# A decoder layer on one core: the residual kept in a ring of four buffers, the loop unrolled by four

## The chip, the cores and the metric

The kernel runs on one core of one Trainium2 chip. The metric is the time of one execution on the device, in microseconds. Five engines work side by side: TensorE (PE in the profile, with its weight loads as PEld), VectorE (DVE), ScalarE (ACT), GpSimd (POOL) and SyncE (SP). They share nothing but memory and semaphores, and here every DMA is issued by SyncE, in the order of its program.

## The reference

The input `x` is 16 batches of 256 tokens by 256 channels. Each batch goes through three residual blocks, each behind a layer norm without scale or shift:

```python
x = x + self_attention(layernorm(x), Wq, Wk, Wv)                 # softmax over axis 1, one head
x = x + cross_attention(layernorm(x), ctx, Wq, bq, Wk, bk, Wv, bv, Wo, bo)   # 16 heads of 16
x = x + channel_mix(layernorm(x), W_r, W_k, W_v, mu_r, mu_k)     # sigmoid gate * relu(k)^2 W_v
```

All is float32. The piece that matters here is the second residual: the result of the first block, called `x1` in the kernel, is needed again much later, when the cross attention's output projection is there: `x2 = x1 + bo + concat @ Wo`.

## The kernel before

Every batch is one [128 x 2 x 256] tile, tokens on partitions. Products are made of three float32r products each (high times high, high times low, low times high), so most results are split into a high part (ScalarE) and a low part (VectorE or GpSimd). The work of one batch is a long chain: self attention (`hT, gT, v, t, pT, out`), the cross attention's keys and queries (`kT, vx, h2T, qT`), which SyncE stacks by DMA into `KX` and `QX` (`k_stack`, `q_stack`, L485, six DMAs of each per batch), 16 products for the row maxima (`max0` to `max15`, L988, each reduced by VectorE at L1167), 16 heads of scores with their exponentials (L1000, L782), the weighted sums (`weigh`, L1015), a round trip of the result through DRAM to divide by the denominators (`o_write, den_read, rec_write, val_read, rec_read`), and the tail (`proj, h3T, gate, key, value`).

The batches are pipelined by hand. Each engine has one written order of pieces, in three parts: FILL for the beginning, ORDER for the steady state, and DRAIN for the end. In ORDER a piece is written with its age: in step s, `q_stack0@2` works on batch s-2. The steps 8 to 15 are a loop in the program (`run`, L401): a `Fori` of four iterations, each with two steps written out, so that buffers that alternate by batch parity are fixed at compile time. Semaphore counts that depend on the batch are computed in registers. No engine leaves its written order: an instruction that waits holds up everything behind it on its engine.

The residual takes this way. GpSimd adds the bias `bo` to `x1` and writes `x1b[n]`, with n the parity of the batch (`res_bias@2`, L649). The sum is used two steps later by VectorE (`projected@4`, `take_proj`, L1177). As two buffers are not enough for that distance, SyncE copies the tile in between, from SBUF to SBUF, into one of two more buffers, `x1b_late[n]` (`res_late@3`, `move_residual`, L505): it waits for the sum and for the projection two batches earlier. In SyncE's ORDER the copy stands behind `rows@3 q_zero@2 rec_read1@4` and right ahead of `q_stack0@2 q_stack1@2 store@5`. GpSimd's next write to the same `x1b[n]` waits for the copy (L652), and VectorE's `projected` waits for it too (L1179). There are 16 copies: five in FILL, eight in the loop, three in DRAIN.

The first product of the maxima, `max0`, waits for all six `QX` DMAs of its batch (L979).

Of the kernel before, what the change touches and what calls it, by code (L numbers as in the profile page):

```python
# [54 lines left out]
        fetch5.0 load_c.1 fetch8.0 fetch13.0 load_c.2 load_c.3 fetch11.0 fetch9.0 pad0.0 fetch12.0 k_stack1.0  # L55
        load_x.2 q_zero.0 k_stack0.0 q_stack0.0 q_stack1.0 pad1.0 k_stack0.1 q_zero.1 load_x.3 res_late.0
        k_stack1.1 rows.0 q_stack1.1 q_stack0.1 o_write0.0 den_read0.0 k_stack0.2 q_zero.2 o_write1.0
        rec_write0.0 k_stack1.2 den_read1.0 val_read1.0 val_read0.0 rec_write1.0 rec_read0.0 rows.1 load_x.4
        load_c.4 rec_read1.0 q_stack1.2 q_stack0.2 o_write0.1 res_late.1 load_c.5 den_read0.1 k_stack0.3
        o_write1.1 q_zero.3 k_stack1.3 den_read1.1 rec_write0.1 val_read1.1 val_read0.1 rec_write1.1 rec_read0.1  # L60
        load_x.5 rows.2 rec_read1.1 q_stack0.3 q_stack1.3 o_write0.2 load_c.6 store.0 res_late.2 den_read0.2
        rec_write0.2 val_read0.2 o_write1.2 load_x.6 k_stack1.4 den_read1.2 rec_read0.2 val_read1.2 rec_write1.2
        k_stack0.4 q_zero.4 rec_read1.2 rows.3 q_stack1.4 q_stack0.4 store.1 o_write0.3 den_read0.3 k_stack0.5
        o_write1.3 rec_write0.3 k_stack1.5 den_read1.3 rec_read0.3 val_read0.3 res_late.3 rec_write1.3
        res_late.4 rows.4 load_x.7 val_read1.3 rec_read1.3 q_stack1.5 q_stack0.5 q_zero.5 store.2""",
    "gpsimd": """
# [86 lines left out]
        load_c@1 o_write0@4 load_x@0 den_read0@4 val_read0@4 o_write1@4 k_stack1@2 rec_write0@4 den_read1@4  # L153
        k_stack0@2 rec_write1@4 rec_read0@4 val_read1@4 rows@3 q_zero@2 rec_read1@4 res_late@3 q_stack0@2
        q_stack1@2 store@5""",
# [21 lines left out]
DRAIN = {  # L177
    "sync": """
        res_late.13 load_c.15 o_write0.12 den_read0.12 k_stack1.14 o_write1.12 k_stack0.14 q_zero.14
        rec_write0.12 den_read1.12 val_read1.12 rec_write1.12 val_read0.12 rec_read0.12 rows.13 rec_read1.12  # L180
        q_stack0.14 q_stack1.14 store.11 o_write0.13 res_late.14 den_read0.13 val_read0.13 k_stack0.15
        o_write1.13 k_stack1.15 rec_write0.13 den_read1.13 rec_write1.13 rec_read0.13 val_read1.13 rows.14
        rec_read1.13 q_stack1.15 q_stack0.15 q_zero.15 o_write0.14 den_read0.14 o_write1.14 val_read0.14
        rec_write0.14 store.12 den_read1.14 rec_read0.14 val_read1.14 rec_write1.14 rows.15 rec_read1.14
        store.13 o_write0.15 den_read0.15 val_read0.15 o_write1.15 rec_write0.15 den_read1.15 res_late.15
        val_read1.15 rec_write1.15 rec_read0.15 rec_read1.15 store.14 store.15""",
# [54 lines left out]
def decoder(nc, x, ctx_in, w_query, w_key, w_value, wq, bq, wk, bk, wv, bv, wo, bo, w_r, w_k, w_v, mu_r, mu_k, out):  # L241
    es = ExitStack()
    with es:
# [35 lines left out]
        x1 = sb("x1", [P, NT, D])  # L279
        x1b = [sb(f"x1b{n}", [P, NT, D]) for n in range(2)]  # L280
        x1b_late = [sb(f"x1b_late{n}", [P, NT, D]) for n in range(2)]
        KS, QS = sb("KS", [P, ND, 2, T], F32R), sb("QS", [P, ND, 2, T], F32R)
# [57 lines left out]
        nmax_ready, nmax_scaled, rden_ready = sem("nmax_ready"), sem("nmax_scaled"), sem("rden_ready")  # L340
        x1b_ready, late_moved = sem("x1b_ready"), sems("late_moved")
        k_stacked, q_stacked, q_cleared = sem("k_stacked"), sem("q_stacked"), sems("q_cleared")
# [58 lines left out]
        def run(eng, engine, piece):  # L401

            for name, k, b in pieces_of(FILL[engine]):
                piece(name, k, b, b % 2, b // 2)
            with eng.Fori(0, len(LOOP) // 2) as again:
                for odd in range(2):
                    for name, k, age in pieces_of(ORDER[engine]):
                        n = (odd - age) % 2
                        piece(name, k, again * 2 + (LOOP.start + odd - age), n, again + (LOOP.start + odd - age - n) // 2)
            for name, k, b in pieces_of(DRAIN[engine]):  # L410
                piece(name, k, b, b % 2, b // 2)

# [4 lines left out]
        def _(sp):  # L417
# [86 lines left out]

            def move_residual(b, n):  # L505

                ready, used = counts(b + 1, tail_uses("proj", b - 2))
                sp.wait_ge(x1b_ready, ready)
                if some(used):
                    sp.wait_ge(tail_taken, used)  # L510
                sp.dma_start(x1b_late[n][:, :, :], x1b[n][:, :, :]).then_inc(late_moved[n], 16)

            def maxima_to_rows(b, n):
# [51 lines left out]

            def piece(name, k, b, n, pair):
                if name == "fetch":
                    fetch(FETCH[k])
                elif name == "load_x":
                    load_x(b, n)  # L570
                elif name == "load_c":
                    load_c(b, n)
                elif name == "pad":
                    minus_rows(k)
                elif name == "k_stack":
                    stack(b, n, KX[n], KS, k, (0, 1, 0), "kT", k_stacked)
                elif name == "q_stack":
                    stack(b, n, QX[n], QS, k, (0, 0, 1), "qT", q_stacked)
                elif name == "q_zero":
                    clear_row(b, n)  # L580
                elif name == "res_late":
                    move_residual(b, n)
                elif name == "rows":
                    maxima_to_rows(b, n)
                elif name == "o_write":
                    write_out(b, k)
                elif name == "den_read":
                    read_denominators(b, k)
                elif name == "val_read":
                    read_values(b, k)  # L590
                elif name == "rec_write":
                    write_reciprocals(b, k)
                elif name == "rec_read":
                    read_reciprocals(b, k)
                elif name == "store":
                    store(b)
# [12 lines left out]
        def _(pool):  # L609
# [38 lines left out]

            def residual_bias(b, n, pair):  # L649
                pool.wait_ge(emptied("out", b), uses("out", b))  # L650
                if some(16 * pair):
                    pool.wait_ge(late_moved[n], 16 * pair)  # L652
                pool.tensor_tensor(x1b[n][:, :, :], x1[:, :, :], bo_r[:, :].unsqueeze(1).to_broadcast([P, NT, D]),
                                   ALU.add).then_inc(x1b_ready, 1)
# [41 lines left out]

            def piece(name, k, b, n, pair):
                if name == "pad":
# [5 lines left out]
                elif name == "values":  # L704
                    if first(b):
                        pool.wait_ge(loaded["small"], 16 * 6)
                    values(b, n)
                elif name == "res_bias":
                    residual_bias(b, n, pair)
                elif name == "divide":  # L710
                    divide(b, k)
                elif name == "cat_lo":
                    divide_low(b, k)
                elif name == "step":
                    token_step(b)
                elif name == "mix_lo":
                    mix_low(b, k)
                elif name == "act_sq":
                    key_square(b)
                elif name == "act_lo":  # L720
                    key_low(b)
                elif name == "last_sum":
                    last_sum(b)
# [5 lines left out]
        def _(act_e):  # L729
# [89 lines left out]

            def piece(name, k, b, n, pair):  # L820
                if name == "prepare":
# [56 lines left out]
        def _(pe):  # L878
# [179 lines left out]

            def piece(name, k, b, n, pair):
                if name == "warm":  # L1060
# [20 lines left out]
        def _(dve):  # L1081
# [94 lines left out]

            def take_proj(b, n, pair):  # L1177
                dve.wait_ge(tail_filled, tail_uses("proj", b))
                dve.wait_ge(late_moved[n], 16 * (pair + 1))  # L1179
                if some(b):  # L1180
                    dve.wait_ge(y_ready, b)
                dve.tensor_tensor(x2[:, :, :], tailb[:, :].rearrange("p (a n) -> p a n", a=NT), x1b_late[n][:, :, :],  # L1182
                                  ALU.add).then_inc(tail_taken, 1)
                dve.wait_ge(tail_taken, tail_uses("proj", b))
# [19 lines left out]

            def piece(name, k, b, n, pair):
                rows_of = {1: xin[n], 2: x1, 3: x2}
# [39 lines left out]
                elif name == "projected":  # L1246
                    take_proj(b, n, pair)
                elif name == "mix":
# [29 lines left out]
```

## Time and profile before

| | us |
|---|---|
| median of 3 runs (lowest, highest) | 623.43 (622.5, 627.03) |
| the profiled execution, its own time | 623.23 |
| its span, first to last instruction | 621.4 |
| TensorE busy | 540.1 (87%) |
| VectorE busy | 432.7 (70%) |
| ScalarE busy | 338.4 (54%) |
| GpSimd busy | 276.9 (45%) |
| share of the 16 DMA engines | 48.1% |

The span is 1.8 us shorter than the execution's own time. The mean granted TensorE clock is 0.973 of full speed. One step of the steady state takes some 34 us. Busy shares are means over filling, steady state and draining, so they do not say alone which wait ends last in a step; the chain of waits and the timelines do.

### The profile page before, as it was taken

Reading aid. Unit: us, or ns where it says so; the run is one execution under the profiler, and the core shown is the slowest. Engines: PE = TensorE matmul, PEld = TensorE weight load, DVE = VectorE, ACT = ScalarE, POOL = GpSimd, SP = SyncE. Lnnn points to the kernel's source line nnn. Section 1 sums busy time; section 2 is a strip of 40 time slices with the busy share of each in tenths; the row PEclk is TensorE's granted clock in tenths of the full one; section 3 lists DMA queues with packets and bytes.
Section 4 is the critical chain, followed back from the end, with each engine's and each line's share of the span. In section 5 each row is a group of like instructions: output and inputs, shape, how many; then the busy total and the mean of one; then the engine's idle time right before and its main releaser. Section 6 shows DMA issues by size and latency. Waiting matters only on the chain.

```text
span 621.4 us, 13545 instructions
## 1 busy us (share of the span) xinstructions
PE 540.1 (87%) x4327; PEld 448.2 (72%) x4327; DVE 432.7 (70%) x923; ACT 338.4 (54%) x684; POOL 276.9 (45%) x320
## 2 busy tenths in 40 slices
PE   6498997989899789989897979899888989898996
PEld 6485756777777668776876868687767678666785
DVE  4178594878877586959688787869596987763320
ACT  3250555648484656656483838465564738464511
POOL 5036114345444436354453636363644554435353
PEclk9699999999999998989899999989999999999999
DMA  4546536362736446472636556563727454532300
GB/s 121 111 86 113 68 89 111 80 128 73 149 60 161 74 113 121 100 134 69 127 60 129 102 105 127 94 121 86 125 73 133 99 110 88 115 58 65 98 25 18
DMA packets 74473, 60.88 MB, mean 98 GB/s; under 512 B 16032, under 2 KB 72384, under 8 KB 74432
## 3 DMA queue, kind: packets, MB, share of 16 engines
q1 hardware_dynamic: 74432, 60.36, 48.1%
q8 instruction: 23, 0.38, 0.3%
q14 instruction: 18, 0.15, 0.1%
HBM read 17.57 MB, written 12.85 MB: 49 GB/s over the span
## 4 chain that ended last, share of the span: by engine, by line
PE 37%; DMA 19%; DVE 16%; SPq 12%; issue 9%; POOL 4%; ACT 3%; DVEq 0%; POOLq 0%; ACTq 0%
PE work L883 9%; PE tailb L883 8%; DMA hden<-o_dram 8%; PE score L1000 6%; DVE mx L1167 6%; PE outb L1015 4%; SPq L485 4%; PE max L988 4%; DVE act L1193 3%; DMA QX<-QS 2%; PE work L891 2%; DMA OR<-r_dram 2%; DMA o_dram<-OU 2%; DMA cin<-in_ctx 2%; DVE h L1115 2%
## 5 line engine op out<-in xcount | busy, mean ns | idle before, releaser
L1167 DVE TENSOR_REDUCE mx<-max 128x2 f32<-128x512 f32 x256 | 166.2, 679 | 11.6 <-PE max L988 9.4
L782 ACT ACTIVATE E<-score 128x512 f32<-128x512 f32 x256 | 145.2, 597 | 31.0 <-PE score L1000 27.8
L988 PE MATMUL max<-KX,QX 128*128 128x512 f32 x256 | 105.3, 445 | 16.3 <-DVE mx L1167 9.0
L1000 PE MATMUL score<-QX,KX 128*128 128x256 f32 x512 | 96.5, 292 | 8.4 <-ACT E L782 5.6
L1000 PEld LDWEIGHTS score<-QX,KX 128*128 128x128 f32 x512 | 77.7, 190 | 21.6 <-ACT E L782 12.8
L988 PEld LDWEIGHTS max<-KX,QX 128*128 128x128 f32 x256 | 45.9, 189 | 46.6 <-DVE mx L1167 32.4
L1015 PE MATMUL outb<-E,VX 128*32 128x256 f32 x1024 | 67.0, 388 | 0.0
L664 POOL TENSOR_TENSOR OD<-OD,OR 128x256 f32<-128x256 f32 x32 | 23.6, 737 | 65.8 <-DMA OR<-r_dram 51.9
L685 POOL TENSOR_TENSOR step<-act 128x512 f32<-128x512 f32 x16 | 16.7, 1042 | 63.2 <-ACT act L814 63.2
L1015 PEld LDWEIGHTS outb<-E,VX 128*32 128x32 f32 x1024 | 27.8, 110 | 23.2 <-issue 5.2
L1115 DVE SCALAR_TENSOR_TENSOR h<-x,mv,rs 128x256 f32<-128x256 f32 x64 | 39.6, 659 | 5.1 <-POOL rs L633 4.8
L638 POOL TENSOR_TENSOR V<-v_full,V 128x512 fp32r<-128x512 f32 x16 | 20.5, 1283 | 34.6 <-ACT V L768 34.6
L678 POOL TENSOR_TENSOR XR<-mixr,XR 128x512 fp32r<-128x512 f32 x16 | 21.4, 1339 | 31.8 <-ACT XR L805 31.8
L673 POOL TENSOR_TENSOR step<-h3T 128x512 f32<-128x512 f32 x16 | 16.7, 1042 | 42.3 <-ACT h3T L800 42.3
L633 POOL TENSOR_TENSOR rs<-ve,half 128x2 f32<-128x2 f32 x48 | 33.4, 696 | 3.8
L883 PE MATMUL tailb<-w_wvf,KA 128*128 128x256 f32 x192 | 30.8, 317 | 2.4 <-POOL KA L690 2.4
L1137 DVE TENSOR_REDUCE nmax<-work 128x2 f32<-128x512 f32 x15 | 10.4, 692 | 31.9 <-PE work L883 31.9
L1182 DVE TENSOR_TENSOR x<-tailb,x1b_late 128x512 f32<-128x512 f32 x16 | 11.1, 692 | 30.4 <-PE tailb L883 30.4
L631 POOL TENSOR_TENSOR ve<-mv,eps 128x2 f32<-128x2 f32 x48 | 9.4, 196 | 49.9 <-DVE mv L1108 49.7
L883 PEld LDWEIGHTS tailb<-w_wvf,KA 128*128 128x128 f32 x192 | 27.9, 220 | 3.2 <-issue 3.2
L1201 DVE SCALAR_TENSOR_TENSOR ff<-gate,tailb 128x512 f32<-128x512 f32 x16 | 11.0, 685 | 27.1 <-PE tailb L883 26.8
L678 POOL TENSOR_TENSOR XK<-act,XK 128x512 fp32r<-128x512 f32 x16 | 20.5, 1280 | 19.4 <-ACT XK L805 19.4
(159 smaller groups left out, 1195.0 us busy)
## 6 DMA issues: line engine op xcount, KB each, us to landing
KX<-KS SPq DMA_DIRECT2D x96, 128.0 KB, 4.1
QX<-QS SPq DMA_DIRECT2D x96, 128.0 KB, 4.6
o_dram<-OU SPq DMA_DIRECT2D x32, 256.0 KB, 2.2
xin<-in_x SPq DMA_DIRECT2D x16, 256.0 KB, 2.8
x1b_late<-x1b SPq DMA_DIRECT2D x16, 256.0 KB, 3.2
OD<-o_dram SPq DMA_DIRECT2D x32, 128.0 KB
OR<-r_dram SPq DMA_DIRECT2D x32, 128.0 KB
out<-ff SPq DMA_DIRECT2D x16, 256.0 KB, 4.5
```

What stands on the lines that cost most here:

```text
L485: sp.dma_start(dst[row:row + DK, heads, :].bitcast(F32), parts[:, par, part, :].bitcast(F32)).then_inc(done, 16)
L633: pool.tensor_tensor(ln["rs"][:, :], ln["ve"][:, :], half[:, :], ALU.pow).then_inc(ln["s_rs"], 1)
L638: pool.tensor_tensor(parts[:, 1, :, :], full[:, :, :], parts[:, 0, :, :].bitcast(F32), ALU.subtract).then_inc(done, 1)
L664: pool.tensor_tensor(OD[:, t, :], OD[:, t, :], OR[:, t, :], ALU.mult).then_inc(cat_ready[t], 1)
L678: pool.tensor_tensor(parts[:, 1, :, :], full[:, :, :], parts[:, 0, :, :].bitcast(F32), ALU.subtract).then_inc(mix_lo[n], 1)
L782: act_e.activation(E[:, h % PB, :], scoreb[h % 2][:, :], ACT.Exp, scale=HEAD_SCALE).then_inc(exp_done, 1)
L883: ins = pe.matmul(dst, lhs[:, a, k, cols_l], rhs[:, b, k, cols_r], start=(k == 0 and i == 0), stop=(k == tiles - 1 and i == 2))
L988: ins = pe.matmul(max_bank(name)[:, :], QX[n][:, i, tile(t)], KX[n][:, i:H:HB, :], start=True, stop=True)
L1000: ins = pe.matmul(scoreb[h % 2][:, T * t:T * (t + 1)], KX[n][:, h, tile(t)], QX[n][:, h % HB, :], start=True, stop=True)
L1015: ins = pe.matmul(outb[VW * j:VW * (j + 1), T * (g % 2):T * (g % 2 + 1)], VX[n][:, t, h, :], E[:, h % PB, T * t:T * (t + 1)], start=(t == ...
L1115: ins = dve.scalar_tensor_tensor(out=ln["h"][:, t, :], in0=src[:, t, :], scalar=ln["mv"][:, t, 0:1], in1=ln["rs"][:, t:t + 1].to_broadcast ...
L1167: dve.tensor_reduce(mx[:, t, i:H:HB], max_bank(name)[:, :].rearrange("p (h k) -> p h k", h=2), AX.X, ALU.max).then_inc(max_taken, 1)
```

## The change

The DMA copy, its two target buffers and its semaphore are taken out. `x1b` becomes a ring of four buffers, chosen by the batch number modulo four. VectorE reads the residual straight from the ring and waits for GpSimd's sum (`x1b_ready`); GpSimd, ahead of writing a buffer again, waits until the projection four batches earlier has been taken. As the buffer now depends on the batch modulo four, the loop body has four steps written out, and the loop has two iterations in place of four. The 16 `res_late` pieces are deleted from SyncE's order; no other piece is moved.

```diff
 ORDER "sync":
-        k_stack0@2 rec_write1@4 rec_read0@4 val_read1@4 rows@3 q_zero@2 rec_read1@4 res_late@3 q_stack0@2
+        k_stack0@2 rec_write1@4 rec_read0@4 val_read1@4 rows@3 q_zero@2 rec_read1@4 q_stack0@2
         q_stack1@2 store@5
...
-        x1b = [sb(f"x1b{n}", [P, NT, D]) for n in range(2)]
-        x1b_late = [sb(f"x1b_late{n}", [P, NT, D]) for n in range(2)]
+        x1b = [sb(f"x1b{n}", [P, NT, D]) for n in range(4)]
...
-                piece(name, k, b, b % 2, b // 2)
-            with eng.Fori(0, len(LOOP) // 2) as again:
-                for odd in range(2):
+                piece(name, k, b, b % 2, b // 2, b % 4)
+            with eng.Fori(0, len(LOOP) // 4) as again:
+                for step_no in range(4):
                     for name, k, age in pieces_of(ORDER[engine]):
-                        n = (odd - age) % 2
-                        piece(name, k, again * 2 + (LOOP.start + odd - age), n, again + (LOOP.start + odd - age - n) // 2)
+                        n, late = (step_no - age) % 2, LOOP.start + step_no - age
+                        piece(name, k, again * 4 + late, n, again * 2 + (late - n) // 2, (step_no - age) % 4)
...
-            def move_residual(b, n):
-
-                ready, used = counts(b + 1, tail_uses("proj", b - 2))
-                sp.wait_ge(x1b_ready, ready)
-                if some(used):
-                    sp.wait_ge(tail_taken, used)
-                sp.dma_start(x1b_late[n][:, :, :], x1b[n][:, :, :]).then_inc(late_moved[n], 16)
...
-            def residual_bias(b, n, pair):
+            def residual_bias(b, quarter):
                 pool.wait_ge(emptied("out", b), uses("out", b))
-                if some(16 * pair):
-                    pool.wait_ge(late_moved[n], 16 * pair)
-                pool.tensor_tensor(x1b[n][:, :, :], x1[:, :, :], ...
+                if some(tail_uses("proj", b - 4)):
+                    pool.wait_ge(tail_taken, tail_uses("proj", b - 4))
+                pool.tensor_tensor(x1b[quarter][:, :, :], x1[:, :, :], ...
...
-            def take_proj(b, n, pair):
+            def take_proj(b, quarter):
                 dve.wait_ge(tail_filled, tail_uses("proj", b))
-                dve.wait_ge(late_moved[n], 16 * (pair + 1))
+                dve.wait_ge(x1b_ready, b + 1)
...
-                dve.tensor_tensor(x2[:, :, :], tailb[:, :].rearrange("p (a n) -> p a n", a=NT), x1b_late[n][:, :, :],
+                dve.tensor_tensor(x2[:, :, :], tailb[:, :].rearrange("p (a n) -> p a n", a=NT), x1b[quarter][:, :, :],
```

## Rows read from the trace of the kernel before

**Rows 1.** Page: busy time, share, instructions of TensorE; then shares of the ending chain.

```profile
PE 540.1 (87%) x4327; PEld 448.2 (72%) x4327; DVE 432.7 (70%) x923; ACT 338.4 (54%) x684; POOL 276.9 (45%) x320
PE 37%; DMA 19%; DVE 16%; SPq 12%; issue 9%; POOL 4%; ACT 3%; DVEq 0%; POOLq 0%; ACTq 0%
```

**Rows 2.** Chain that ended last, 373 to 383 us: start, us, what.

```profile
373.00 0.63 SPq L558
...
373.93 0.54 SPq L511
...
374.71 0.61 SPq L485
...
378.02 4.80 DMA QX<-QS
```

**Rows 3.** TensorE's timeline, four `max0`: start, us, instruction [idle before, releaser].

```profile
349.52 0.50 PE L988 MATMUL max<-KX,QX 128*128 128x512 f32 x1 [0.49 <-DMA QX<-QS]
...
383.14 0.50 PE L988 MATMUL max<-KX,QX 128*128 128x512 f32 x1 [0.65 <-DMA QX<-QS]
...
452.34 0.49 PE L988 MATMUL max<-KX,QX 128*128 128x512 f32 x1 [0.95 <-DMA QX<-QS]
...
486.51 0.50 PE L988 MATMUL max<-KX,QX 128*128 128x512 f32 x1 [1.19 <-DMA QX<-QS]
```

**Rows 4.** Instructions on `x1b_late` and `x1b`: ns min/median/max, first and last start.

```profile
L511 SPq DMA_DIRECT2D x1b_late<-x1b x16: 517/540/564, 58.6 to 585.4; - x16
L1182 DVE TENSOR_TENSOR x<-tailb,x1b_late x16: 691/692/694, 107.9 to 598.3; 128x512 f32<-128x512 f32 x16
...
L653 POOL TENSOR_TENSOR x1b<-x,bo_r x16: 1267/1289/1292, 43.6 to 562.0; 128x512 f32<-128x512 f32 x16
```

**Rows 5.** Timeline, batch 1: the six `QX` stacks issued by SyncE, then `max0`.

```profile
68.25 3.82 SPq L485 DMA_DIRECT2D QX<-QS  x6
...
76.74 0.47 PE L988 MATMUL max<-KX,QX 128*128 128x512 f32 x1 [0.23 <-issue]
```

**Rows 6.** DMA queues, 251 to 320 us: packets, MB, share of 16 engines.

```profile
q8 instruction: 4, 0.07, 0.5%
q14 instruction: 5, 0.04, 0.2%
```

**Rows 7.** DMA queues, 330 to 530 us: the only queue listed.

```profile
q1 hardware_dynamic: 25483, 21.16, 54.3%
```

**Rows 8.** DMA queues, 528 to 621 us, instruction queue.

```profile
q8 instruction: 5, 0.08, 0.4%
```

**Rows 9.** The loop's branch (L405): ns min/median/max, first and last start.

```profile
L405 DVEq COMPARE_BRANCH  x4: 50/60/67, 291.7 to 497.4; - x4
L405 PEldq COMPARE_BRANCH  x4: 76/216/251, 320.5 to 524.2; - x4
```

**Rows 10.** Stretches: us, busy (x instructions) of PE, PEld, DVE, ACT, POOL; PEclk; DMA.

```profile
290.00:324.00 34.00, 30.34 (x240) 25.78 (x236) 26.39 (x56) 19.77 (x42) 16.62 (x19) 0.95 0.52 107
320.50:388.10 67.60, 59.73 (x506) 50.01 (x505) 54.27 (x115) 41.41 (x85) 33.20 (x38) 1.00 0.53 106
```

**Rows 11.** Timelines of DVE, ACT and POOL around the branches at 360.5, 391.0, 349.8 us.

```profile
360.77 0.24 DVE L1108 BATCH_NORM_AGGREGATE mv<-st 128x2 f32<-128x6 f32 x2
360.96 1.29 DVE L1167 TENSOR_REDUCE mx<-max 128x2 f32<-128x512 f32 x2
...
390.94 1.10 ACT L782 ACTIVATE E<-score 128x512 f32<-128x512 f32 x2 [0.59 <-PE score L1000]
...
353.46 1.04 POOL L673 TENSOR_TENSOR step<-h3T 128x512 f32<-128x512 f32 x1 [2.41 <-ACT h3T L800]
```

**Rows 12.** SyncE's waits: us in total, times, longest.

```profile
SPq L525 <- ACT OU L789: 127.8, 25, 13.8
```

**Rows 13.** DMA issues: KB each, median us to landing.

```profile
r_dram<-hrec SPq DMA_DIRECT2D x32, 8.0 KB, 2.3
```

**Rows 14.** Chain that ended last, 325 to 400 us: start, us, what.

```profile
330.83 4.57 DMA hden<-o_dram
```

More of the change, by code:

```diff
@@ L55 @@
         fetch5.0 load_c.1 fetch8.0 fetch13.0 load_c.2 load_c.3 fetch11.0 fetch9.0 pad0.0 fetch12.0 k_stack1.0
-        load_x.2 q_zero.0 k_stack0.0 q_stack0.0 q_stack1.0 pad1.0 k_stack0.1 q_zero.1 load_x.3 res_late.0
+        load_x.2 q_zero.0 k_stack0.0 q_stack0.0 q_stack1.0 pad1.0 k_stack0.1 q_zero.1 load_x.3
         k_stack1.1 rows.0 q_stack1.1 q_stack0.1 o_write0.0 den_read0.0 k_stack0.2 q_zero.2 o_write1.0
         rec_write0.0 k_stack1.2 den_read1.0 val_read1.0 val_read0.0 rec_write1.0 rec_read0.0 rows.1 load_x.4
-        load_c.4 rec_read1.0 q_stack1.2 q_stack0.2 o_write0.1 res_late.1 load_c.5 den_read0.1 k_stack0.3
+        load_c.4 rec_read1.0 q_stack1.2 q_stack0.2 o_write0.1 load_c.5 den_read0.1 k_stack0.3
         o_write1.1 q_zero.3 k_stack1.3 den_read1.1 rec_write0.1 val_read1.1 val_read0.1 rec_write1.1 rec_read0.1
-        load_x.5 rows.2 rec_read1.1 q_stack0.3 q_stack1.3 o_write0.2 load_c.6 store.0 res_late.2 den_read0.2
+        load_x.5 rows.2 rec_read1.1 q_stack0.3 q_stack1.3 o_write0.2 load_c.6 store.0 den_read0.2
         rec_write0.2 val_read0.2 o_write1.2 load_x.6 k_stack1.4 den_read1.2 rec_read0.2 val_read1.2 rec_write1.2
         k_stack0.4 q_zero.4 rec_read1.2 rows.3 q_stack1.4 q_stack0.4 store.1 o_write0.3 den_read0.3 k_stack0.5
-        o_write1.3 rec_write0.3 k_stack1.5 den_read1.3 rec_read0.3 val_read0.3 res_late.3 rec_write1.3
-        res_late.4 rows.4 load_x.7 val_read1.3 rec_read1.3 q_stack1.5 q_stack0.5 q_zero.5 store.2""",
+        o_write1.3 rec_write0.3 k_stack1.5 den_read1.3 rec_read0.3 val_read0.3 rec_write1.3 rows.4 load_x.7 val_read1.3 rec_read1.3 q_stack1.5 q_stack0.5 q_zero.5 store.2""",
     "gpsimd": """
@@ L177 @@
 DRAIN = {
-    "sync": """
-        res_late.13 load_c.15 o_write0.12 den_read0.12 k_stack1.14 o_write1.12 k_stack0.14 q_zero.14
+    "sync": """ load_c.15 o_write0.12 den_read0.12 k_stack1.14 o_write1.12 k_stack0.14 q_zero.14
         rec_write0.12 den_read1.12 val_read1.12 rec_write1.12 val_read0.12 rec_read0.12 rows.13 rec_read1.12
-        q_stack0.14 q_stack1.14 store.11 o_write0.13 res_late.14 den_read0.13 val_read0.13 k_stack0.15
+        q_stack0.14 q_stack1.14 store.11 o_write0.13 den_read0.13 val_read0.13 k_stack0.15
         o_write1.13 k_stack1.15 rec_write0.13 den_read1.13 rec_write1.13 rec_read0.13 val_read1.13 rows.14
@@ L184 @@
         rec_write0.14 store.12 den_read1.14 rec_read0.14 val_read1.14 rec_write1.14 rows.15 rec_read1.14
-        store.13 o_write0.15 den_read0.15 val_read0.15 o_write1.15 rec_write0.15 den_read1.15 res_late.15
+        store.13 o_write0.15 den_read0.15 val_read0.15 o_write1.15 rec_write0.15 den_read1.15
         val_read1.15 rec_write1.15 rec_read0.15 rec_read1.15 store.14 store.15""",
@@ L340, in decoder @@
         nmax_ready, nmax_scaled, rden_ready = sem("nmax_ready"), sem("nmax_scaled"), sem("rden_ready")
-        x1b_ready, late_moved = sem("x1b_ready"), sems("late_moved")
+        x1b_ready = sem("x1b_ready")
         k_stacked, q_stacked, q_cleared = sem("k_stacked"), sem("q_stacked"), sems("q_cleared")
@@ L403, in run @@
             for name, k, b in pieces_of(FILL[engine]):
-                piece(name, k, b, b % 2, b // 2)
-            with eng.Fori(0, len(LOOP) // 2) as again:
-                for odd in range(2):
+                piece(name, k, b, b % 2, b // 2, b % 4)
+            with eng.Fori(0, len(LOOP) // 4) as again:
+                for step_no in range(4):
                     for name, k, age in pieces_of(ORDER[engine]):
-                        n = (odd - age) % 2
-                        piece(name, k, again * 2 + (LOOP.start + odd - age), n, again + (LOOP.start + odd - age - n) // 2)
+                        n, late = (step_no - age) % 2, LOOP.start + step_no - age
+                        piece(name, k, again * 4 + late, n, again * 2 + (late - n) // 2, (step_no - age) % 4)
             for name, k, b in pieces_of(DRAIN[engine]):
-                piece(name, k, b, b % 2, b // 2)
+                piece(name, k, b, b % 2, b // 2, b % 4)
         block = es.enter_context(nc.Block())
@@ L564, in store, with piece @@
                 sp.dma_start(out_b, ff[:, :, :]).then_inc(stored, 16)
-            def piece(name, k, b, n, pair):
+            def piece(name, k, b, n, pair, quarter):
                 if name == "fetch":
@@ L580, in piece @@
                     clear_row(b, n)
-                elif name == "res_late":
-                    move_residual(b, n)
                 elif name == "rows":
@@ L647, in values @@
                                    ALU.add).then_inc(values_ready, 1)
-            def residual_bias(b, n, pair):
+            def residual_bias(b, quarter):
                 pool.wait_ge(emptied("out", b), uses("out", b))
-                if some(16 * pair):
-                    pool.wait_ge(late_moved[n], 16 * pair)
-                pool.tensor_tensor(x1b[n][:, :, :], x1[:, :, :], bo_r[:, :].unsqueeze(1).to_broadcast([P, NT, D]),
+                if some(tail_uses("proj", b - 4)):
+                    pool.wait_ge(tail_taken, tail_uses("proj", b - 4))
+                pool.tensor_tensor(x1b[quarter][:, :, :], x1[:, :, :], bo_r[:, :].unsqueeze(1).to_broadcast([P, NT, D]),
                                    ALU.add).then_inc(x1b_ready, 1)
@@ L695, in last_sum, with piece @@
                 pool.tensor_tensor(ff[:, :, :], x2[:, :, :], ff[:, :, :], ALU.add).then_inc(y_ready, 1)
-            def piece(name, k, b, n, pair):
+            def piece(name, k, b, n, pair, quarter):
                 if name == "pad":
@@ L708, in piece @@
                 elif name == "res_bias":
-                    residual_bias(b, n, pair)
+                    residual_bias(b, quarter)
                 elif name == "divide":
@@ L818, in key_high, with piece @@
                 act_e.activation(KA[:, 0, :, :], act[:, :, :], ACT.Square).then_inc(act_hi, 1)
-            def piece(name, k, b, n, pair):
+            def piece(name, k, b, n, pair, quarter):
                 if name == "prepare":
@@ L1057, in spin, with piece @@
                     pe.matmul(maxb[0][:, 0:P], ident[:, :], ident[:, :], start=True, stop=True)
-            def piece(name, k, b, n, pair):
+            def piece(name, k, b, n, pair, quarter):
                 if name == "warm":
@@ L1203, in gated, with piece @@
                     .then_inc(tail_taken, 1)
-            def piece(name, k, b, n, pair):
+            def piece(name, k, b, n, pair, quarter):
                 rows_of = {1: xin[n], 2: x1, 3: x2}
@@ L1246, in piece @@
                 elif name == "projected":
-                    take_proj(b, n, pair)
+                    take_proj(b, quarter)
                 elif name == "mix":
```

## The prediction

> **What bounds the kernel now.** I read the page first. TensorE is busy 87% of the span, but it holds only 37% of the chain that ended last; DMA holds 19% and SyncE's queue 12% [rows 1]. So the steady state is no plain TensorE bound: every step has a stretch in which the end hangs on what SyncE issues one after another. Next I read the chain inside one step. From 373.00 us it runs down SyncE's list without a pause: the read of the reciprocals (L558), the residual's copy (L511), the six stacks into QX (L485), the landing of the last of them, and then max0 [rows 2]. The copy is on the chain though nobody needs its data: the stacks are queued behind it on the same engine.
>
> The last view decides what this is worth: does TensorE really wait for QX at max0? It does for the four batches that start at 349.5, 383.1, 452.3 and 486.5 us, for 0.49, 0.65, 0.95 and 1.19 us [rows 3]. For the other four batches of the loop, and all others, the timeline has no wait for these stacks: TensorE comes to max0 when they have landed.
>
> **The copy, removed.** The copy starts at 373.93 and the first stack at 374.71: 0.78 us for the issue, the register moves and the waits behind it [rows 2]. The issue alone is 0.54 us, the same for all 16 [rows 4]. Without it the stacks are issued 0.78 us earlier.
>
> Would they also land faster, with 256 KB less in the DMA engines ahead of them? The nearest row is batch 1, whose stacks have no copy ahead of them: from the first issue to max0 76.74 - 68.25 = 8.49 us [rows 5]. In the step above, with the copy ahead, it is 383.14 - 374.71 = 8.43 us [rows 2, 3]. So the copy's bytes cost the stacks nothing that shows; I take 0 for this.
>
> The gain is in each batch the lesser of 0.78 and the wait at max0: 0.49 + 0.65 + 0.78 + 0.78 = **2.7 us**. It carries over: the next round trip through DRAM starts from a VectorE instruction that follows max0, so a step that begins earlier passes this on. Bounds: 0 if TensorE is held by something else right behind max0; 3.3 us, the sum of the four waits, if the landing is quicker too.
>
> In FILL and DRAIN the copy costs nothing today: there it stands ahead of waits that are longer, and SyncE waits 127.8 us in all for one thing, ScalarE's copy of the attention output [rows 12]. If that cover were gone, eight copies by 0.78 us, 6 us, could be gained there; no wait at max0 backs that.
>
> **The waits, exchanged.** VectorE's wait at the projection is for GpSimd's sum now. First to first and last to last, the sum starts 64 and 36 us ahead of its use [rows 4], so it is long there; GpSimd's wait is for a projection two steps back. The instructions are the same in number and size. I cost both at 0; the cover is over 30 us.
>
> **The loop, unrolled by four.** Two effects. First, taken branches fall from three to one on each engine. On TensorE the branch takes 216 ns (median) and at the exit, not taken, 76 ns [rows 9]: two branches by 0.14 us, **0.3 us** gained on TensorE; those of the others I count as hidden (0 to 0.6 us, two by 0.3, if VectorE's are not).
>
> Second, code. In the loop's first pass on TensorE, 251 to 320 us, the instruction queues bring 4 packets (0.07 MB) and 5 packets (0.04 MB) [rows 6]; between 330 and 530 us, in the later passes, no instruction queue is listed at all [rows 7]; behind the loop the packets come again [rows 8]. So the two-step bodies are kept and repeated without a fetch, and code outside is brought in as it is reached. A body of four steps is twice that: on TensorE about 0.14 MB. Whether that is still kept, no row shows. If not, the one branch back, taken after step 11, lands on code that has to be fetched. I take this as the likelier, for the reason given against rival 1.
>
> What such a fetch costs is not in the trace. From below: 0, if it is brought ahead. The nearest rows: a small DMA of 8 KB lands 2.3 us after its issue [rows 13], and the same size behind other traffic 4.57 us [rows 14], the upper bound. The instruction queues are listed apart from the data's [rows 6], with few packets, so I take 2.3 us each.
> - TensorE, at 388.1 us, the end of two steps from the branch at 320.5 [rows 9, 10]: no row shows work that covers it, so all **2.3 us** count.
> - VectorE, at 360.5: its last instructions ahead of the branch end at 361.0, and the maximum behind it starts at once [rows 11] and feeds TensorE and the next round trip: 2.3 - 0.5 = **1.8 us**.
> - ScalarE, at 391.0: two exponentials run until 392.0 around its branch [rows 11], so some 1.0 us is covered: **1.3 us**; TensorE's weighted sums wait for the second.
> - GpSimd, at 349.8, idles 2.4 us ahead of its next late piece anyway [rows 11]; SyncE waits long for ScalarE in each step [rows 12]. 0 each; if that cover were short, up to 2.3 each.
>
> **Sum.** 2.3 + 1.8 + 1.3 - 2.7 - 0.3 = +2.4 us. The profiled execution took 623.23 us (span 621.4 and 1.8 around it), 0.2 under the median of 623.43, so I add to the former: **625.6 us**.
>
> **Rivals.**
> 1. *The longer bodies are still kept.* For it: today's bodies repeat without a single fetch [rows 7], so there is some room. Against: packets already come piece by piece as the code advances [rows 6, 8], which does not look like a store with much to spare. Time: 623.23 - 2.7 - 0.3 = 620.2 us.
> 2. *Fetches are dear (slower).* The place is the one branch back on TensorE, VectorE and ScalarE; the price is 4.57 us each, less the covered 0.5 and 1.0: 12.2 us. TensorE, stopped that long, may then be granted the lower of its clock's two levels (1.2 for 2.4 GHz) for a while: a step at a mean of 0.95 in place of 1.00 loses 0.05 x 34 = 1.7 us [rows 10]. 623.23 + 12.2 + 1.7 - 3.0 = 634.1 us. It decides from about 3.7 us a fetch (9.6 - 3.0 is over 6.2).
> 3. *The copy was worth more.* SyncE's chain gives 0.78 us in each of the loop's eight steps, the bodies are kept: 6.2 + 0.3, 616.7 us. Against: four of the eight show no wait at max0.
>
> That the change doesn't do what it says can be left out: the DMA is deleted from the written order.
>
> **Chances.** Forecast 0.52, rival 1 0.30, rival 2 0.13, rival 3 0.05. The forecast's own range is 622 to 630 (gain 0 to 3.3, fetches of 1.3 to 3.7 us). The range for 8 in 10 takes in rival 1 with its bounds and the forecast, and leaves out rival 3 and most of rival 2: 618.5 to 631. About 1%, 6.2 us, is what a measurement of this kernel can tell from no change. Faster by more: rival 3, 0.05. Slower by more: rival 2 and the forecast's upper edge, 0.14. Within: 0.81.
>
> **What would show it.** In the changed profile: SyncE's first stack some 0.2 us behind the end of L558's issue; the waits of max0 for QX down to 0.6 us in all; no 256 KB copy in the issues. For the fetches: instruction packets in mid loop, some 68 us after each engine's first pass, and an idle stretch of about 2 us right behind the taken branch on TensorE near 388, VectorE near 360 and ScalarE near 391. If no instruction packet moves there, rival 1 holds; if the idle stretches are over 3.7 us, rival 2; if the steps shorten by 0.8 us without waits at max0, rival 3. The forecast is wrong in kind if VectorE waits at the projection for GpSimd's sum.

## The result: one per cent slower, by code that has to be fetched again

The changed kernel took 629.7 us (median of 4 runs, 627.0 to 631.6), the kernel before beside it 623.0 us. The ratio is 1.0098, with a 95% interval of 1.0056 to 1.0140. In a second session, 12 runs beside 29 of the kernel before, it was 1.0051 (1.0016 to 1.0085), 625.2 against 621.9 us. The change makes the kernel slower by 3 to 7 us, and both parts that the prediction saw are in the trace.

First the part that was meant. The page of the changed kernel, busy time and shares of the ending chain:

```profile
PE 548.3 (87%) x4327; PEld 454.8 (72%) x4327; DVE 433.2 (69%) x923; ACT 338.8 (54%) x684; POOL 276.4 (44%) x320
PE 42%; DVE 19%; DMA 14%; issue 10%; SPq 7%; POOL 4%; ACT 3%; DVEq 0%; POOLq 0%; ACTq 0%
```

TensorE's waits in the changed kernel (waiter, line, releaser: us in total, times, longest):

```profile
PE score L987 <- issue: 3.5, 1, 3.5
...
PE max L975 <- DMA QX<-QS: 0.7, 1, 0.7
```

SyncE's share of the chain fell from 12% to 7%, DMA's from 19% to 14% [rows 1]. Of the four waits of max0 for the stacks [rows 3] one is left, 0.7 us. SyncE's timeline shows why: the stacks follow the reciprocals' read (L547) directly, with 0.25 us between the end of one and the start of the other, where the copy stood before [rows 2].

```profile
374.41 0.63 SPq L547 DMA_DIRECT2D OR<-r_dram  x1
375.29 3.89 SPq L482 DMA_DIRECT2D QX<-QS  x6
```

Then the other part. The DMA queues of the changed kernel between 330 and 530 us (packets, MB, share); in the kernel before no instruction queue was listed in this stretch [rows 7]:

```profile
q8 instruction: 15, 0.25, 0.5%
q14 instruction: 12, 0.10, 0.2%
```

Between 389.7 and 393.7 us, while TensorE stands at its branch, this is all that the DMA queues move, one packet:

```profile
q8 instruction: 1, 0.02, 1.4%
```

The gaps of VectorE (from 359.1 us) and ScalarE (from 397.4 us) hold one packet of q14 each, beside other traffic.

And TensorE's, VectorE's and ScalarE's timelines where each reaches the loop's one branch back (start, length, instruction, idle before):

```profile
389.74 0.40 PE L987 MATMUL score<-QX,KX 128*128 128x256 f32 x2
393.59 0.79 PE L987 MATMUL score<-QX,KX 128*128 128x256 f32 x2 [3.46 <-issue]
...
359.39 0.23 DVE L1095 BATCH_NORM_AGGREGATE mv<-st 128x2 f32<-128x6 f32 x2
362.44 1.29 DVE L1154 TENSOR_REDUCE mx<-max 128x2 f32<-128x512 f32 x2 [2.81 <-issue]
...
397.29 0.60 ACT L769 ACTIVATE E<-score 128x512 f32<-128x512 f32 x1 [2.28 <-PE score L987]
400.09 0.60 ACT L769 ACTIVATE E<-score 128x512 f32<-128x512 f32 x1 [2.20 <-issue]
```

"issue" as the releaser means that the engine waited for nothing that the profile shows. Before, the same places had no gap: on VectorE the maximum began as the aggregation ended [rows 11], and TensorE went on behind its branch at 388.1 us:

```profile
388.21 0.79 PE L1000 MATMUL score<-QX,KX 128*128 128x256 f32 x4
```

The branch itself, and the instruction that begins each of the two passes, FUSED_REGOPS (ns min/median/max, first and last start). The first of an engine's two branches is taken, and the last FUSED_REGOPS follows it:

```profile
L402 SPq FUSED_REGOPS  x2: 174/178/183, 209.4 to 343.9; - x2
L402 DVEq FUSED_REGOPS  x2: 85/85/85, 224.3 to 362.3; - x2
...
L402 SPq COMPARE_BRANCH  x2: 40/50/59, 343.5 to 486.7; - x2
...
L402 DVEq COMPARE_BRANCH  x2: 55/59/63, 359.1 to 502.6; - x2
L402 PEldq COMPARE_BRANCH  x2: 79/1905/3731, 389.7 to 529.4; - x2
```

TensorE's branch takes 3,731 ns where it took 251 at most [rows 9]. VectorE's is short (63 ns at most), but its next instruction starts 3.2 us after the branch; SyncE's, whose four steps are 275 records of the trace where VectorE's are 380, starts 0.4 us after it. What this does to the steps is read from max0 of four batches:

```profile
347.60 0.50 PE L975 MATMUL max<-KX,QX 128*128 128x512 f32 x1
...
384.13 0.50 PE L975 MATMUL max<-KX,QX 128*128 128x512 f32 x1
...
423.31 0.49 PE L975 MATMUL max<-KX,QX 128*128 128x512 f32 x1 [0.73 <-DMA QX<-QS]
...
457.51 0.50 PE L975 MATMUL max<-KX,QX 128*128 128x512 f32 x1
```

The step with VectorE's gap takes 36.5 us where it took 33.6 [rows 3], the two with TensorE's and ScalarE's 73.4 where they took 69.2 [rows 3]: 7 us in three steps. The clock has a part in the second number. Stretches of the changed kernel (us, busy per engine, granted clock, DMA):

```profile
389.70:393.10 3.40, 0.44 (x3) 0.19 (x2) 3.40 (x6) 1.70 (x3) 1.38 (x1) 0.99 0.02 5
393.10:396.50 3.40, 2.91 (x12) 2.82 (x13) 0.03 (x1) 0.60 (x1) 0.00 (x0) 0.50 0.02 5
```

TensorE stands for 3.4 us and is then granted half its clock, 1.2 in place of 2.4 GHz, for the next 3.4 us. One more thing must be kept apart: the page's row of the clock

```profile
PEclk9698898999999799999899989999899999989999
```

shows 0.7 in the 14th slice (from 205 us), ahead of the loop, where no engine has branched. It does not come from the long loop: the kernel without the copy and with loops of two steps (below) shows 0.7 in the same slice, and a second profile of the changed kernel shows 0.9. It may be a reason why this profile (span 629.8) is at the slow end.

### The profile page after: what moved, and what is told of

It reads as the page before. It is cut to its first block, busy times and chain, and to the rows that moved or that the text cites. A ratio compares the mean times of both kernels' runs of the same rounds, so it can differ in the third digit from the quotient of the medians.

```text
span 629.8 us, 13439 instructions
## 1 busy us (share of the span) xinstructions
PE 548.3 (87%) x4327; PEld 454.8 (72%) x4327; DVE 433.2 (69%) x923; ACT 338.8 (54%) x684; POOL 276.4 (44%) x320
## 4 chain that ended last, share of the span: by engine, by line
PE 42%; DVE 19%; DMA 14%; issue 10%; SPq 7%; POOL 4%; ACT 3%; DVEq 0%; POOLq 0%; ACTq 0%
PE work L870 11%; PE tailb L870 10%; DVE mx L1154 7%; PE score L987 7%; DMA hden<-o_dram 5%; PE max L975 4%; PE outb L1002 4%; SPq L482 3%; DVE act L1180 2%; DMA o_dram<-OU 2%; PE work L878 2%; DMA OR<-r_dram 2%; DVE h L1102 2%; DVE st L1086 2%; DMA cin<-in_ctx 2%
## 5 line engine op out<-in xcount | busy, mean ns | idle before, releaser
L769 ACT ACTIVATE E<-score 128x512 f32<-128x512 f32 x256 | 145.5, 597 | 36.8 <-PE score L987 30.8
L975 PE MATMUL max<-KX,QX 128*128 128x512 f32 x256 | 107.5, 453 | 14.1 <-DVE mx L1154 9.6
L1169 DVE TENSOR_TENSOR x<-tailb,x1b 128x512 f32<-128x512 f32 x16 | 11.1, 692 | 33.5 <-PE tailb L870 33.5
L870 PE MATMUL tailb<-w_wo,catT 128*128 128x256 f32 x192 | 28.2, 301 | 0.7 <-POOL catT L655 0.7
```

Of the source, the lines that this page charges most:

```text
L769: act_e.activation(E[:, h % PB, :], scoreb[h % 2][:, :], ACT.Exp, scale=HEAD_SCALE).then_inc(exp_done, 1)
L870: ins = pe.matmul(dst, lhs[:, a, k, cols_l], rhs[:, b, k, cols_r], start=(k == 0 and i == 0), stop=(k == tiles - 1 and i == 2))
L975: ins = pe.matmul(max_bank(name)[:, :], QX[n][:, i, tile(t)], KX[n][:, i:H:HB, :], start=True, stop=True)
```

## The experiments

Two questions: does the code explain the loss, and if so, on which engine; and what is the copy worth by itself. All kernels were timed in five rounds beside the kernel before. The loop's number of steps was made a choice per engine, as no engine but VectorE and GpSimd indexes the ring, with 8 meaning that the steps are written out without a loop:

```diff
-            with eng.Fori(0, len(LOOP) // 4) as again:
-                for step_no in range(4):
+            steps = STEPS[engine]
+            if steps == len(LOOP):
+                for s in LOOP:
+                    for name, k, age in pieces_of(ORDER[engine]):
+                        b = s - age
+                        piece(name, k, b, b % 2, b // 2, b % 4)
+            else:
+                with eng.Fori(0, len(LOOP) // steps) as again:
+                    for step_no in range(steps):
...
```

**The long loop alone, with the copy** (the kernel before with 4 steps on every engine):

> The kernel before with its copy of the residual and its two buffers, only the loop written out four steps at a time on every engine. Theory (code fetch): the time lost comes from the one branch back, which lands on code no longer kept, on TensorE, VectorE and ScalarE; the idle stretches of the changed kernel there are 3.5, 2.8 and 2.2 us, so this kernel is slower than before by 6 to 9 us, 629 to 632, and its trace shows instruction packets between 330 and 520 us. Rival (the ring): the loss comes from reading the ring directly or from stacks that start earlier; then the long loop alone changes nothing, 622 to 624.

Measured: 629.3 us, ratio 1.0111 (1.0058 to 1.0163), 6 runs. TensorE's and VectorE's waits:

```profile
PE max L996 <- DMA QX<-QS: 4.5, 5, 1.0
PE max L996 <- issue: 4.2, 4, 1.8
PE score L1008 <- issue: 3.4, 1, 3.4
...
DVE mx L1175 <- issue: 2.8, 1, 2.8
```

The loss is there without the ring, with the same two gaps, and the waits for the stacks are still there too. The rival (the ring) falls.

**The ring without a branch to lost code** (VectorE 8, GpSimd 4, the others 2):

> The changed kernel (ring of four, no copy), but only GpSimd keeps a loop of four steps; SyncE, ScalarE and TensorE, whose pieces do not index the ring, have the loop of two steps again, and VectorE has the eight steps written out with no loop. No engine branches back to code that is not kept. Theory (code fetch): no idle stretch at a branch, and the copy's removal shows alone: 623 - 2.7 - 0.2 = 620, 618 to 621. Rival (the ring): as slow as the changed kernel, 628 to 631.

Measured: 621.0 us, 0.9970 (0.9934 to 1.0006). TensorE's branch is as before the change:

```profile
L410 PEldq COMPARE_BRANCH  x4: 76/216/246, 318.0 to 522.5; - x4
```

So the ring loses nothing. Whether it gains, the interval does not say.

**No loop, with the copy** (8 on every engine):

> The kernel before with its copy, the eight steps of the loop written out on every engine, no branch at all; the semaphore counts are constants. Theory (code fetch): code that runs straight on is brought ahead, so all the extra instruction packets cost nothing; three taken branches and the register arithmetic go: 621 to 623. Rival (the extra packets themselves cost time, by contention on the DMA engines): slower than before by 3 us or more, 626 or over.

Measured: 620.4 us, 0.9957 (0.9926 to 0.9988). The page's row of the queue shows that this kernel fetches nearly as much code as the changed one, whose page has 38 packets on q8; it costs nothing that shows when code runs straight on:

```profile
q8 instruction: 35, 0.57, 0.5%
```

It is a little faster than before, and than expected. SyncE's timeline around the copy suggests one reason:

```profile
369.21 0.62 SPq L566 DMA_DIRECT2D OR<-r_dram  x1
369.94 0.54 SPq L519 DMA_DIRECT2D x1b_late<-x1b  x1
370.57 4.13 SPq L493 DMA_DIRECT2D QX<-QS  x6
```

With constant counts the copy takes 0.63 us of SyncE's list, not 0.78 [rows 2], and the entry ahead of it is closer too; in this trace max0 waits for no stack.

**The changed kernel once more:**

> The changed kernel once more, beside the others on the same chip. Both theories: 1% slower than before, 628 to 631, with the idle stretches of 3.5 us on TensorE and 2.8 us on VectorE at the branch back in the same places, if they are a property of the code and not of one execution.

Measured: 625.2 us, 1.0051 (1.0016 to 1.0085); the gaps are 3.5 us on TensorE and 2.6 us on VectorE. The gaps are a property of the code; the time is under the 628 to 631 us that were expected. The ratio is half the first one; the intervals overlap.

**No loop, no copy** (ring, 8 on every engine):

> The changed kernel (ring, no copy) with the eight steps written out on every engine, no branch, constant semaphore counts. Theory (code fetch): no idle stretch behind a branch and no copy; against the kernel with the copy written out straight, 620.4, it shows the copy alone: 2.7 us less by the four waits at max0, 617 to 619. Rival (the copy is worth nothing where its wait is covered by TensorE): same as that kernel, 620 to 621.

Measured: 621.0 us, 0.9978 (0.9949 to 1.0007), the same as with the copy written out straight. Where max0 does not wait for the stacks, the copy's removal gives nothing that shows: the rival holds.

**One engine at a time, with the ring.** Only TensorE long (SyncE and ScalarE 2, GpSimd 4, VectorE 8):

> The ring with the short loops of SyncE and ScalarE and straight VectorE, but TensorE with the loop of four steps: only TensorE branches to code that is not kept. Against the ring without a refetch, 621.0. Theory (stalls add): one idle stretch of 3.5 us on TensorE, on the path in full: 624 to 625. Rival (only one engine's stall decides): as slow as the changed kernel, 625 to 626, or, if another engine decides, 621.

Measured: 626.1 us, 1.0023 (0.9973 to 1.0074), with one gap of 3.2 us. Median and ratio differ, as its runs spread from 617.9 to 629.3; by the ratio it is 0.5% over the ring without a refetch, by the median 5 us. So it does not decide between the theory and its rival.

Only VectorE long (GpSimd 4 as always with the ring; SyncE, ScalarE and TensorE 2):

> The ring with short loops on SyncE, ScalarE and TensorE, and the loop of four steps on VectorE (and on GpSimd, as always with the ring): only VectorE branches to code that is not kept. Against the ring without a refetch, 621.0. Theory (stalls add): one idle stretch of 2.6 to 2.8 us on VectorE, most of it on the path: 623 to 624. Rival (only TensorE's stall decides, VectorE's is absorbed): 621.

Measured: 622.6 us, 0.9994 (0.9960 to 1.0028), with one gap of 2.9 us. It lies between the two theories.

Only TensorE short, the others 4:

> The changed kernel with only TensorE's loop back at two steps; VectorE, ScalarE, SyncE and GpSimd keep four. VectorE and ScalarE branch to code that is not kept. Theory (stalls add): 621.0 + 2.3 for VectorE + 1 to 2 for ScalarE, 624 to 625.5, and TensorE has no idle stretch behind its branch. Rival (only TensorE's stall decides): 621.

Measured: 620.2 us, 0.9960 (0.9923 to 0.9997). VectorE's and ScalarE's waits show both gaps in full:

```profile
DVE mx L1163 <- issue: 3.1, 1, 3.1
...
ACT E L778 <- issue: 2.1, 1, 2.1
```

and yet the kernel is faster than before, which the theory that stalls add (624 to 625.5) did not expect. Its interval lies clear below that of the changed kernel in its second session (1.0016 to 1.0085), from which it differs by TensorE's loop alone. That the loss goes when TensorE's loop is short is shown; how it divides among the engines is taken up below.

**The copy's removal alone** (loops of two steps). The kernel leaves the first block's result and the bias out of the second sum; VectorE adds zeros in their place. GpSimd's wait for the copy goes with it:

```diff
                 elif name == "res_late":
-                    move_residual(b, n)
+                    pass
...
-                if some(16 * pair):
-                    pool.wait_ge(late_moved[n], 16 * pair)
+                if first(b):
+                    pool.memset(x1b_late[0][:, :, :], 0.0)
...
-                dve.wait_ge(late_moved[n], 16 * (pair + 1))
+                dve.wait_ge(x1b_ready, b + 1)
```

> The kernel before, loops of two steps everywhere, with the copy not issued; VectorE adds a buffer of zeros in place of the residual (this leaves the first block's result and the bias out of the second sum), so no ring and no longer loop is needed. It shows the copy's removal alone. Theory (four waits at max0): 2.7 us faster than before, about 619.5. Rival (what is late next takes it back: TensorE comes to max0 later by itself): the waits of max0 for QX are gone from the trace and the time is within 1 us of before, 621.5 to 622.5.

Measured: 619.5 us against 621.9, 0.9957 (0.9931 to 0.9982): 2.7 us by the ratio, 1.1 to 4.3 by its interval. No wait of max0 for the stacks is left, where the prediction would leave 0.6 us of the four [rows 3]. Two of them:

```profile
381.84 0.50 PE L988 MATMUL max<-KX,QX 128*128 128x512 f32 x1
...
450.11 0.50 PE L988 MATMUL max<-KX,QX 128*128 128x512 f32 x1
```

The place of the gain is less clear than its size. From the max0 near 246 us to the one seven steps later the trace is 3.2 us shorter than before (237.9 for 241.1), but the four steps that ended in a wait [rows 3] give 0.8 of it, the three others 2.4.

**One engine at a time, with the copy** (the others 2). TensorE:

> The kernel before with its copy; only TensorE's loop has four steps. Theory (TensorE's stall decides, and the lower clock behind it adds): 3.5 us idle behind the branch plus up to 1.7 us of lower clock, 4 to 6 us slower than before, 626 to 628. Rival (the three stalls add by their lengths): 3.5 us slower, 625.5, with the rest of the 7 us of the long loop from VectorE and ScalarE.

Measured: 624.7 us against 621.9, 1.0030 (0.9997 to 1.0063). The gap in the timeline, and the stretch behind it (us, busy per engine, granted clock, DMA):

```profile
390.21 0.50 PE L1008 MATMUL score<-QX,KX 128*128 128x256 f32 x2 [3.29 <-issue]
```

```profile
390.10:393.50 3.40, 3.29 (x32) 2.85 (x36) 0.96 (x3) 1.44 (x3) 0.00 (x0) 1.00 0.02 5
```

Here the clock stays full behind the gap, and the median's loss, 2.8 us, is under the gap's length and under what either theory expected. VectorE:

> The kernel before with its copy; only VectorE's loop has four steps. Theory (TensorE's stall decides): an idle stretch of 2.8 us on VectorE, of which the step's slack takes most: 0 to 1 us slower than before, 622 to 623. Rival (the three stalls add): 2.3 us slower, 624 to 625.

Measured: 624.1 us, 1.0023 (0.9994 to 1.0052), with a gap of 2.6 us. The medians differ by 2.2 us, the rival's size (stalls add), not the theory's. ScalarE:

> The kernel before with its copy; only ScalarE's loop has four steps. Theory (TensorE's stall decides): an idle stretch of about 2 us on ScalarE, most of it taken by slack: 0 to 1 us slower than before, 622 to 623. Rival (the three stalls add): 1.3 to 2 us slower, 623.5 to 624.

Measured: 621.3 us, 0.9985 (0.9950 to 1.0020), with a gap of 2.2 us. ScalarE's gap by itself costs nothing that can be measured. For VectorE the times disagree: some 0.2% slower here, nothing beside ScalarE's gap with the ring. And with the copy the three single losses add to 0.4%, where the long loop on all engines lost 1.1%.

The 14 traces say more than the times. Each has one step (from one batch's max0 to the next, starting between 341 and 348 us) in which VectorE branches, and a next one in which TensorE and ScalarE do:

| step | traces | us, lowest to highest | mean |
|---|---|---|---|
| first, with VectorE's gap | 6 | 35.4 to 36.8 | 36.3 |
| first, without it | 8 | 33.6 to 34.9 | 34.2 |
| second, TensorE and ScalarE long | 3 | 38.4 to 39.2 | 38.9 |
| second, TensorE alone long | 2 | 36.9 to 37.8 | 37.3 |
| second, ScalarE alone long | 2 | 33.5 to 34.0 | 33.8 |
| second, neither | 7 | 33.5 to 34.9 | 34.2 |

VectorE's gap lengthens its step by some 2 us, in the ring with TensorE's short loop too (35.9). TensorE's gap lengthens its own by some 3 us, ScalarE's by nothing; both together by 4.6 (the clock falls to half in all three of these traces, and in one of the two with TensorE's alone). For the long loop that makes 6.6 us of the loss of 7. So these traces speak for stalls that add, ScalarE's alone excepted. Why the ring with TensorE's short loop is no slower over the whole kernel stays open; its runs spread from 614.7 to 626.4 us.

## Why the prediction was right, and what was off

- *The copy's removal.* 2.7 us was the term; the run that does only this gives 2.7 us, within 1.1 to 4.3, and the waits at max0 go. That the gain arises at these four waits is not shown: in the trace most of it falls into the other steps, so the close agreement is in part luck. It holds in this loop only: with straight code, where SyncE is quicker by itself, nothing is left to gain.
- *The copy's bytes at 0, the exchanged waits at 0.* The first was argued from batch 1, where max0 does not wait for the stacks [rows 5], so that its 8.49 us do not time them; but the stacks' median landing, 4.6 us before and 4.5 us without the copy, bears the 0 out. In the changed kernel VectorE's wait ahead of the projection's sum is for TensorE's product, all 16 times, never for GpSimd.
- *The branches saved.* No run shows these 0.3 us by themselves.
- *The bodies do not stay.* The likelier of two cases, and the one that came: instruction packets in mid loop and a gap behind the taken branch on the three engines named, near 389.7, 359.1 and 397.4 us, none on GpSimd and SyncE. Rival 1 falls, rival 3 with it; its 6.2 us for the copy also lie outside the 1.1 to 4.3 us of the copy's removal alone.
- *The price of a fetch.* This term was mis-sized. It was put at 2.3 us, by a small DMA's landing [rows 13]. The gaps measure 3.2 to 3.6 us on TensorE in five traces, 2.6 to 3.1 on VectorE, 2.1 to 2.2 on ScalarE where a row names it, the cover already taken off: in the changed profile 3.5 + 2.8 + 2.2 = 8.5 us in place of 5.4. The upper bound, 4.57 us [rows 14], held.
- *The stalls on the path.* I let each count but for the work ahead of it. By the steps VectorE's 1.8 us are some 2.0 and TensorE's 2.3 some 3.1; ScalarE's 1.3 us was wrong where it stalls alone (0.9985, and no longer step). With TensorE's and ScalarE's gaps in one step it is 4.6 us, for 2.3 + 1.3 = 3.6.
- *The clock.* I priced it in rival 2 only. In four of the five traces with TensorE's gap the clock falls to half, at the latest 1.5 us behind the gap; in the fifth it does not.

Forecast 625.6, measured 629.7 and, in the second session, 625.2 us: the first lies 4 us over the forecast, towards rival 2, whose fetches were to be 4.57 us each. The mechanism was right. That the second comes so near is luck in part: the fetches were dearer than put, but less of them than their lengths lies on the path. With the steps' 2.0 + 4.6 in place of the 5.4 the sum would have been 626.8 us.

By the Trainium skill ("Runtime: NRT & Kernel Launch", Instruction fetch mechanics) a taken branch to code outside the window that the engine holds stalls for a fetch, and TensorE's instruction memory holds 2,048 instructions. The trace agrees for TensorE: the two-step body, 1,151 records of the trace, repeats without a packet [rows 7], the four-step one, 2,290 records, does not. For the other engines the page gives 512 instructions, refilled in blocks of 256. VectorE's four steps are 380 records of the trace, register and semaphore work included, and yet are fetched again. So here the size alone does not tell what stays; how VectorE's body lay in such blocks, no run shows.

## What to carry to other kernels

An unrolled loop is paid for where it branches back: look whether the instruction queues are silent in the loop's later passes, and if they are, that is a thing to keep. Unroll only the engines whose code needs it (here GpSimd and VectorE), and leave TensorE's loop short, or write the whole out straight: the ring with TensorE's loop at two steps took 620.2 us, the copy with no loop at all 620.4, both under the kernel before. To see what a stall costs, compare the length of its own step across traces: that told VectorE's 2 us, which the whole kernel's times left open. A DMA on the issuing engine's list can cost its issue time even where nobody waits for its data: here 2.7 us in a loop whose max0 waited for the DMAs behind it, and nothing that shows with straight code, where no max0 waited.

## What the runs showed of the hardware

- A taken branch to code that is kept costs TensorE 0.2 us, to code that is not 3.6 to 3.9 us (the branch's own length, five traces), with one instruction packet in the gap, though the same code read straight on is fetched at no visible cost (35 packets of 16 KB).
- With the copy, only TensorE long: 38 packets on q8 for 23 before, q14 as before (18). Only VectorE or only ScalarE long: 25 or 24 on q14, q8 as before. So q8 brings TensorE's code here, and q14 that of these two.
- Bodies of 377 and 380 records (ScalarE, VectorE) are fetched again at the branch back; SyncE's of 275 is not: its next instruction starts 0.4 us after the branch, VectorE's 3.2.
- In this kernel a gap of 3.2 to 3.3 us on TensorE alone lengthens its step by some 3 us, one of 2.6 to 3.1 us on VectorE by some 2 us, and one of 2.1 to 2.2 us on ScalarE without TensorE's by nothing that shows.
